# Unused matmuls in TensorE's waits of a gated cross-attention block, with all engines' orders planned anew

## The chip, the cores and the metric

The kernel runs on the eight cores of one Trainium2 chip. Each core computes four of the 32 batches with all the weights; no core talks to another. The time is the device time of the slowest core, in microseconds (us). Engines are named as in the profile: PE (TensorE), DVE (VectorE), ACT (ScalarE), POOL (GpSimd) and SP (SyncE, which issues most of the loads).

## What is computed

```python
def _mha(q_in, k_in, v_in, ..., mask):              # 16 heads of 16, D = 256
    q = (q_in @ wq + bq).reshape(Bq, Sq, NH, dh).transpose(0, 2, 1, 3)   # k and v alike
    scores = jnp.where(mask == 0, -1e9, jnp.einsum('bhqd,bhkd->bhqk', q, k) / math.sqrt(dh))
    out = jnp.einsum('bhqk,bhkd->bhqd', jax.nn.softmax(scores, axis=-1), v)
    return out.transpose(0, 2, 1, 3).reshape(Bq, Sq, Dm) @ wo + bo

def _L0_xattn_ref(x, encoder_output, ...):
    x = _ln(x + _mha(x, x, x, ..., tgt_mask), ln1_g, ln1_b)
    x = _ln(x + _mha(x, encoder_output, encoder_output, ..., src_mask), ln2_g, ln2_b)
    return _ln(x + jax.nn.relu(x @ ff_w1 + ff_b1) @ ff_w2 + ff_b2, ln3_g, ln3_b)

def _L0_ffn_ref(x, w_gate, w_up, w_down):           # weights to -1, 0, 1; activations to 8 bits
    return _bitlinear(jax.nn.silu(_bitlinear(x, w_gate)) * _bitlinear(x, w_up), w_down)

x = x + jnp.tanh(g_xattn[0]) * _L0_xattn_ref(_layernorm(x), ctx_1024, ...)
x = x + jnp.tanh(g_ffn[0]) * _L0_ffn_ref(_layernorm(x), w_gate, w_up, w_down)
```

x and ctx_1024 are 32 x 128 x 256, the hidden widths are 1024.

## The kernel before

A core works on two groups (g = 0 and 1) of two batches (b = 0 and 1) of 128 tokens each. The stages of a group are A (self-attention), B (cross-attention), C (feed-forward with relu) and E (gated feed-forward with ternary weights); Ap and Bp prepare A and B. A step is written g:stage.name with its batch and part, as in `0:B.scores.1.0`. The names are:

- T transposes the normalised activations on PE (lines 722 and 729), ACT copies them to hT (573). K, Q and V are the projections (687, with their bias at 695); ACT copies the high 16-bit part (975, 971), DVE computes the low part (1138, 1130), and SP sends Q and K in pieces to the stacked tiles stk_Q and stk_K (618; steps inK and inQ). DVE zeroes the rest of those tiles with four memsets (1070, the steps set.zero).
- smax computes the scores of four heads on PE (a mask product at 786 or 789, then 793) into one of two banks, and DVE takes the row maxima (1152). M transposes the 16 maxima of a batch on PE (803), ACT copies them to mT (997).
- scores computes the scores of eight heads on PE into the tile st, of which there is one (816 to 823). ACT takes the exponentials twice (990, 992), POOL their difference elo (1386). values multiplies them with V (838 to 841), DVE divides by the sum (1171, 1173).
- O transposes the result (851), W projects it (699, 687), DVE adds and takes statistics (1183, 1112), POOL the inverse root (1377), and N normalises (1191, 1199).
- C.T, C.F, C.F2, and E.TQ, E.GU (gate and up), E.DN (down) are the products of the two feed-forward parts. set.* are preparations that are made once: set.w puts a projection's weight columns in head order (half on ACT, 938, half on DVE, 1078), set.bv makes a product of a bias (ACT 945, PE 676, DVE 1082 to 1086), set.rows splits the bias vectors in two 16-bit parts (DVE 1074 and 1075; SP sends them to memory and back to the tile brows, 626 and 629), set.abs, mean, scale and clip make the weights of E ternary.

PE's products other than smax, st and av go to one of three banks lin_A, lin_B, lin_C. The order of all steps on each engine is a written table ORDER, the bank of each step another, BANK; both were made by a planner ahead of time. Each engine goes through its list and waits on semaphores: PE first for its bank to be drained, then for its data. Matmuls of 32-bit operands go through PE in two passes, each a row of its own in the trace.

Of the kernel before, what the change touches and what calls it, by code (L numbers as in the profile page):

```python
# [66 lines left out]
def evacuates(step):  # L67
# [7 lines left out]
    if step[0:2] == ("C", "F"):  # L75
# [39 lines left out]
        0:Ap.T 0:set.bv.0 0:Ap.Q 0:Bp.K 0:Ap.K 0:Ap.V 0:Bp.V 1:Ap.T 1:Ap.Q 1:Ap.K 1:Ap.V 0:A.smax.0.0  # L115
        0:A.smax.0.1 0:A.smax.0.2 0:A.smax.0.3 0:A.smax.1.0 0:set.bv.1 0:A.M.0 0:A.smax.1.1
        0:A.scores.0.0 0:A.smax.1.2 0:A.smax.1.3 0:set.mean.0 0:A.scores.0.1 0:A.M.1 1:A.smax.0.0
        1:A.smax.0.1 0:A.scores.1.0 1:A.smax.0.2 1:A.smax.0.3 1:Bp.V 0:A.scores.1.1 1:A.M.0
        0:A.values.0.0 0:A.values.0.1 1:A.smax.1.0 1:A.scores.0.0 0:A.O.0 0:A.W.0 0:A.values.1.0
        0:A.values.1.1 1:A.scores.0.1 1:A.smax.1.1 0:A.O.1 0:set.mean.1 0:A.W.1 1:A.values.0.0 1:Bp.K  # L120
        0:Bp.T 0:Bp.Q 1:A.smax.1.2 1:A.smax.1.3 1:A.M.1 1:A.scores.1.0 0:set.mean.2 1:A.values.0.1
        1:A.scores.1.1 0:B.smax.0.0 1:A.O.0 0:B.smax.0.1 1:A.values.1.0 0:B.smax.0.2 0:B.smax.0.3
        1:A.W.0 0:B.smax.1.0 0:B.M.0 1:A.values.1.1 0:B.scores.0.0 1:A.O.1 1:A.W.1 0:B.smax.1.1
        0:B.scores.0.1 0:B.values.0.0 1:Bp.T 0:B.smax.1.2 0:B.smax.1.3 1:Bp.Q 0:B.values.0.1 0:B.M.1
        0:B.O.0 0:B.W.0 0:B.scores.1.0 1:B.smax.0.0 1:B.smax.0.1 0:C.T.0 1:B.smax.0.2 0:B.scores.1.1
        1:B.smax.0.3 0:B.values.1.0 1:B.smax.1.0 1:B.M.0 0:C.F.0.1 1:B.smax.1.1 1:B.scores.0.0
        1:B.smax.1.2 0:B.values.1.1 0:C.F.0.0 0:B.O.1 1:B.smax.1.3 1:B.scores.0.1 0:B.W.1 1:B.values.0.0
        0:C.F2.0 1:B.M.1 1:B.values.0.1 0:C.T.1 1:B.scores.1.0 1:B.O.0 0:C.F.1.0 1:B.W.0 0:C.F.1.1
        0:E.TQ.0 1:B.scores.1.1 0:E.GU.0.0 0:C.F2.1 0:E.GU.0.1 0:E.GU.0.2 1:C.T.0 1:B.values.1.0
        1:B.values.1.1 0:E.GU.0.3 1:C.F.0.1 1:B.O.1 1:C.F.0.0 1:B.W.1 1:C.F2.0 0:E.TQ.1 0:E.DN.0.0  # L130
        0:E.DN.0.1 0:E.GU.1.0 1:C.T.1 0:E.GU.1.1 0:E.GU.1.2 1:C.F.1.0 1:C.F.1.1 0:E.GU.1.3 1:E.TQ.0
        0:E.DN.0.2 1:E.GU.0.0 1:E.GU.0.1 1:C.F2.1 1:E.GU.0.2 0:E.DN.1.0 0:E.DN.1.1 1:E.GU.0.3 0:E.DN.1.2
        1:E.TQ.1 1:E.GU.1.0 1:E.GU.1.1 1:E.GU.1.2 1:E.GU.1.3 1:E.DN.0.0 1:E.DN.0.1 1:E.DN.0.2 1:E.DN.1.0
# [16 lines left out]
        0:set.w.1 0:Ap.norm 0:Ap.N 0:set.rows 1:Ap.norm 0:set.w.4 0:set.w.5 0:set.w.0 0:set.bv.0 0:Ap.Q  # L150
        1:Ap.N 0:Ap.K 0:Ap.V 0:set.mask 0:Bp.V 0:set.zero.0 1:Ap.Q 0:set.zero.1 0:set.zero.2
        0:A.smax.0.0 0:A.smax.0.1 1:Ap.K 0:A.smax.0.2 0:Bp.K 0:A.smax.0.3 0:A.smax.1.0 0:A.smax.1.1
        0:set.bv.1 0:set.zero.3 0:A.smax.1.2 0:A.smax.1.3 1:A.smax.0.0 1:A.smax.0.1 0:set.mean.0 1:Ap.V
        1:A.smax.0.2 1:A.smax.0.3 0:set.gate 0:A.values.0.1 1:A.smax.1.0 1:Bp.V 0:A.O.0 0:A.W.0
        0:A.values.1.1 0:A.O.1 0:A.N.0 0:A.W.1 0:A.N.1 0:set.mean.1 1:A.smax.1.1 0:set.clip.0
        1:A.smax.1.2 1:A.smax.1.3 1:Bp.K 0:Bp.Q 0:set.mean.2 1:A.values.0.1 0:B.smax.0.0 0:B.smax.0.1
        1:A.O.0 0:B.smax.0.2 0:B.smax.0.3 1:A.W.0 1:A.values.1.1 0:B.smax.1.0 1:A.N.0 1:A.O.1 1:A.W.1
        0:B.smax.1.1 1:A.N.1 0:set.clip.1 1:Bp.Q 0:B.values.0.1 0:B.smax.1.2 0:B.smax.1.3 0:B.O.0
        0:set.clip.2 0:B.W.0 0:B.N.0 0:set.scales 1:B.smax.0.0 1:B.smax.0.1 1:B.smax.0.2 1:B.smax.0.3
# [1294 lines left out]
```

## Time and profile before

| | us |
|---|---|
| median of 3 runs (191.36 to 192.84) | 192.51 |
| the profiled execution's own time | 192.83 |
| its span, core 7, the slowest | 191.0 |
| PE busy, core 7 | 148.2 (78%) |
| DVE busy | 127.2 (67%) |
| ACT busy | 83.1 (43%) |
| POOL busy | 59.6 (31%) |

The span is counted from a core's first to its last instruction. The granted clock is the share of TensorE's full clock (2.4 GHz) that the throttle let through. Busy times of PE are modelled, as matmuls overlap; a busy engine is not always one at its peak.

### The profile page before, as it was taken

The numbers are of one execution on the slowest core, as the hardware profiler recorded it, in microseconds if no ns is written. First come the engines' busy times: TensorE is split into PE (matmuls) and PEld (weight loads), VectorE is DVE, ScalarE is ACT, GpSimd is POOL, SyncE is SP. The second block draws the span as 40 slices with busy tenths as digits, with TensorE's granted clock in tenths as the row PEclk, the third lists the DMA queues.
The fourth block names the chain that finished last, engine by engine and source line by source line (L and its number), as shares of the span: only waits on it lengthen the run. The fifth ranks groups of instructions, "written<-read, shape, count | busy, mean of one in ns | idle before, by whom it ended". The sixth has DMA issues, their size and how long they took to land.

```text
span 191.0 us, 3581 instructions; the slowest of 8 cores (185.4 to 191.0 us)
## 1 busy us (share of the span) xinstructions
PE 148.2 (78%) x1362; PEld 115.7 (61%) x1362; DVE 127.2 (67%) x322; ACT 83.1 (43%) x117; POOL 59.6 (31%) x63
## 2 busy tenths in 40 slices
PE   0027998687797876798883979999999999964882
PEld 0015876455585754676662759988969859732461
DVE  0381247886795688339566872688979979879841
ACT  2042226305457945842291172535432363262661
POOL 7495000000756510573551144451451121011000
PEclk9999999979999999669699699999999999999558
DMA  4855694938709501479105100000000000000001
GB/s 126 202 199 160 225 122 50 145 74 175 265 3 137 197 0 40 101 254 211 60 2 91 22 0 5 0 3 0 0 0 3 0 3 0 29 0 3 27 2 53
DMA packets 8025, 14.29 MB, mean 75 GB/s; under 512 B 1456, under 2 KB 6214, under 8 KB 7369
## 3 DMA queue, kind: packets, MB, share of 16 engines
q1 hardware_dynamic: 7398, 13.92, 31.2%
q10 hardware_dynamic: 611, 0.15, 0.6%
q8 instruction: 11, 0.18, 0.4%
q14 instruction: 5, 0.04, 0.1%
HBM read 9.34 MB, written 0.54 MB: 52 GB/s over the span
## 4 chain that ended last, share of the span: by engine, by line
PE 43%; DVE 16%; issue 15%; POOL 10%; ACT 8%; DMA 6%; SPq 1%; POOLq 0%; DVEq 0%; ACTq 0%
PE lin_C L687 10%; POOL elo L1386 7%; PE lin_B L687 7%; PE lin_A L687 4%; DMA late<-in_pairs 3%; DMA stk_K<-qk_AK 3%; ACT ehi L992 2%; PE lin_C L897 2%; PE lin_B L676 2%; POOL lrs L1377 2%; DVE nm_A L1152 2%; ACT e L990 2%; PE smax L793 2%; DVE h L1199 1%; PE st L823 1%
## 5 line engine op out<-in xcount | busy, mean ns | idle before, releaser
L1386 POOL TENSOR_TENSOR elo<-e,ehi 128x1024 f16<-128x1024 f32 x16 | 35.0, 2185 | 55.5 <-ACT ehi L992 55.5
L1377 POOL TENSOR_TENSOR lrs<-lve,neghalf 128x1 f32<-128x1 f32 (+1 forms) x18 | 10.9, 606 | 54.3 <-DVE lve L1122 54.3
L821 PE MATMUL st<-stk_Q,stk_K 128*128 128x128 f16 x128 | 18.6, 231 | 0.0
L1152 DVE TENSOR_REDUCE nm_B<-smax 128x4 f32<-128x512 f32 x16 | 10.7, 685 | 7.7 <-PE smax L793 7.6
L990 ACT ACTIVATE e<-st,xcol 128x1024 f32<-128x1024 f32 x8 | 8.9, 1116 | 15.8 <-PE st L823 15.8
L793 PEld LDWEIGHTS smax<-stk_K,stk_Q 128*128 128x128 f16 x128 | 10.6, 104 | 5.1 <-issue 1.7
L821 PEld LDWEIGHTS st<-stk_Q,stk_K 128*128 128x128 f16 x128 | 13.4, 104 | 0.2
L793 PE MATMUL smax<-stk_K,stk_Q 128*128 128x128 f16 x128 | 13.2, 228 | 0.0
L1152 DVE TENSOR_REDUCE nm_A<-smax 128x4 f32<-128x512 f32 x16 | 10.5, 685 | 3.5 <-PE smax L793 3.4
L990 ACT ACTIVATE e<-st 128x1024 f32<-128x1024 f32 x8 | 8.2, 1022 | 8.4 <-PE st L823 8.4
L838 PE MATMUL av<-vhi_all,ehi 128*128 128x17 f16 x128 | 11.0, 171 | 0.7 <-POOL elo L1386 0.6
L838 PEld LDWEIGHTS av<-vhi_all,ehi 128*128 128x128 f16 x128 | 10.2, 96 | 1.6 <-POOL elo L1386 1.1
L841 PE MATMUL av<-vhi_all,elo 128*128 128x17 f16 x128 | 11.0, 171 | 0.0
L729 PE MATMUL lin_C<-ident,h 128*128 128x128 f32 x8 | 1.7, 350 | 11.1 <-DVE h L1309 11.1
L841 PEld LDWEIGHTS av<-vhi_all,elo 128*128 128x128 f16 x128 | 10.0, 96 | 0.0
L823 PE MATMUL st<-mT_A,head_row 128*128 128x128 bf16 x64 | 9.8, 233 | 0.0
L687 PE MATMUL lin_B<-hT_C,w 128*128 128x128 f32 x64 | 9.3, 288 | 0.0
L816 PE MATMUL st<-mask_add,ident_huge 128*128 128x512 bf16 x16 | 6.6, 411 | 3.2 <-ACT ehi L992 2.8
L992 ACT ACTIVATE ehi<-st,xcol 128x1024 f16<-128x1024 f32 x8 | 8.9, 1108 | 0.0
L823 PE MATMUL st<-mT_B,head_row 128*128 128x128 bf16 x64 | 8.7, 229 | 0.0
L786 PE MATMUL smax<-mask_add,ident_huge 128*128 128x512 bf16 x16 | 6.5, 409 | 2.8 <-DVE nm_A L1152 1.7
L687 PEld LDWEIGHTS lin_B<-hT_C,w 128*128 128x128 f32 x64 | 8.4, 192 | 0.3
(263 smaller groups left out, 421.4 us busy)
## 6 DMA issues: line engine op xcount, KB each, us to landing
w<-in_ff_w SPq DMA_DIRECT2D x2, 1024.0 KB, 6.2
late<-in_pairs SPq DMA_DIRECT2D x2, 512.0 KB, 7.8
late<-in_w_gate SPq DMA_DIRECT2D x1, 1024.0 KB, 7.0
stk_Q<-qk_AQ SPq DMA_DIRECT2D x8, 128.0 KB, 4.1
stk_K<-qk_AK SPq DMA_DIRECT2D x8, 128.0 KB, 4.8
late<-in_w_up SPq DMA_DIRECT2D x1, 1024.0 KB, 8.5
stk_K<-qk_BK SPq DMA_DIRECT2D x8, 128.0 KB, 4.3
late<-in_w_down SPq DMA_DIRECT2D x1, 1024.0 KB, 6.6
```

The costliest lines, as they stand in the source:

```text
L687: mm = eng.matmul(dst, lhs(k), rhs(k), start=(start and k == 0), stop=(end and k == n_k - 1))
L793: mm = eng.matmul(bank[:, i * P:(i + 1) * P], stk[g, "Q"][:, h, tok], stk[g, "K"][:, h, tok], start=False, stop=True, skip_group_check=True)
L816: eng.matmul(st[:, k2 * 512:(k2 + 1) * 512], ident_huge[:, :], mbT.unsqueeze(1).to_broadcast([P, 4, P]), start=True, stop=True)
L821: eng.matmul(dst, stk[st_.g, "K"][:, h, tok], stk[st_.g, "Q"][:, h, tok], start=(s == "B"), stop=False, skip_group_check=True)
L823: mm = eng.matmul(dst, head_row[:, h, :], mT[s][:, b, :], start=False, stop=True, skip_group_check=True)
L838: eng.matmul(dst, high_e, vhi[s][st_.g][:, b, h, :], start=True, stop=False, skip_group_check=True)
L841: mm = eng.matmul(dst, low_e, vhi[s][st_.g][:, b, h, :], start=False, stop=True, skip_group_check=True)
L990: eng.activation(e32[:, (n - 1) % 2, :], st[:, :], ACT.Exp, scale=SCORE, bias=mask)
L992: eng.activation(ehi[:, (n - 1) % NE, :], st[:, :], ACT.Exp, scale=SCORE, bias=mask).then_inc(st_drained, 1)
L1152: eng.tensor_reduce(nm[s][:, b, 4 * part:4 * part + 4], smax[(turn - 1) % 2][:, :].rearrange("p (h k) -> p h k", h=4), AX_X, ALU.max, nega ...
L1377: eng.tensor_tensor(lrs[n][:, a:b], lve[n][:, a:b], neghalf[:, 0:b - a], ALU.pow).then_inc(ln_rstd[n], 1)
L1386: eng.tensor_tensor(elo[:, (k - 1) % NE, :], e32[:, (k - 1) % 2, :], ehi[:, (k - 1) % NE, :], ALU.subtract).then_inc(elo_ready, 1)
```

## The change

Two things are changed together. PE gets a new helper, `occupy`: behind the wait for its bank and ahead of the wait for its data, a step that stands in the table FILL issues so many matmuls of a 128x128 16-bit identity with that identity, broadcast to 512 columns, into the bank that the step itself fills. The step's own first matmul starts its accumulation anew, so nothing reads their result. There are 73 of them ahead of 35 steps. In smax and scores the wait for the bank is moved ahead of the waits for the data, to make room for it.

```diff
+FILL = """
+    0:Ap.T=2 1:Ap.T=4 0:Bp.K=3 1:Ap.Q=1 0:A.M.0=1 0:set.mean.0=2 0:A.values.1.0=1 1:Bp.K=1
+    1:A.smax.1.1=2 1:A.values.0.0=2 1:A.scores.1.0=3 0:set.mean.1=1 1:A.scores.1.1=1 0:B.smax.0.0=5
+    1:A.O.1=2 0:B.smax.1.1=1 1:A.W.1=3 0:B.scores.0.1=1 0:set.mean.2=4 0:B.M.1=8 0:B.W.0=1
+    1:B.smax.0.0=4 0:E.GU.0.2=1 1:B.O.1=1 1:C.T.1=1 0:E.GU.1.3=1 1:E.GU.0.2=3 0:E.DN.1.0=2
+    0:E.DN.1.1=1 0:E.DN.1.2=2 1:E.GU.1.1=1 1:E.GU.1.2=2 1:E.DN.0.0=2 1:E.DN.0.2=2 1:E.DN.1.2=1
+"""
...
+            def occupy(st_, bank):
+                for _ in range(FILL.get((st_.g, st_.step), 0)):
+                    eng.matmul(bank, identb[:, :], identb[:, :].unsqueeze(1).to_broadcast([P, 4, P]), start=True, stop=True)
...
                 bank, fill, drain, before, after = st_.job()
                 wait(eng, drain, before)
+                occupy(st_, bank[:, :])
                 eng.wait_ge(max_ready[s], G * st_.g + b + 1)
...
             def scores(st_, s, b, hf):
+                wait(eng, st_drained, count("scores", st_.g, st_.step, 0))
+                occupy(st_, st[:, 0:512])
                 if hf == 0:
                     eng.wait_ge(*st_.read((s, "M", b)))
...
                 tok = slice(b * P, (b + 1) * P)
-                wait(eng, st_drained, count("scores", st_.g, st_.step, 0))
...
 ORDER = {
...
     "POOL": """
-        0:set.const 0:Ap.norm 0:set.heads 0:set.spread 1:Ap.norm 0:A.scores.0.0 0:A.scores.0.1
+        0:set.const 0:Ap.norm 0:set.spread 1:Ap.norm 0:set.heads 0:A.scores.0.0 0:A.scores.0.1
```

The same call stands behind the bank's wait of the other steps of PE. The second thing is that ORDER, for all five engines, and BANK are new; of its 49 entries 29 name another bank. Every work step of before is still there, once. Line numbers of after lie some 7 to 22 higher.

ACT at the start of the program (hT_A is the transposed input of A, w_AQ and the like the projections' weights in head order, res_A is used as the bv step's buffer, qk_AQ is A's Q), before and then after:

```order
L573 ACTIVATE hT_A<-lin_C 128x512
L938 ACTIVATE w_AQ<-late 128x256
L938 ACTIVATE w_BK<-late 128x256
L938 ACTIVATE w_AK<-late 128x256
L938 ACTIVATE w_BQ<-late 128x256
L945 ACTIVATE res_A<-ones,bvcol 128x128 x2
L975 ACTIVATE qk_AQ<-lin_C 128x512
```

```order
L960 ACTIVATE w_AK<-late 128x256
L960 ACTIVATE w_AQ<-late 128x256
L580 ACTIVATE hT_A<-lin_B 128x512
L960 ACTIVATE w_BQ<-late 128x256
L997 ACTIVATE qk_AQ<-lin_C 128x512
L967 ACTIVATE res_A<-ones,bvcol 128x128 x2
```

Two weight copies moved ahead of hT_A, and the two others and the bv step's buffers are no longer all between hT_A and Q. PE follows suit: its bv product, which stood between the first transpose and Q, stands behind K. On DVE the bias split and the statistics of x moved ahead of the weight copies, and all four memsets ahead of the first row maximum; on SP the bias rows moved ahead of three pairs of weights.

PE where the second batch of group 0 in stage B gets its maxima, 0:B.M.1 (nm_B are the maxima, o_B the attention's result, lin_A to lin_C the banks), before and then after:

```order
L841 MATMUL av<-vhi_all,elo 128x17
L803 MATMUL lin_B<-identb,nm_B 128x128
L851 MATMUL lin_A<-ident,o_B 128x128 x2
L699 MATMUL lin_A<-brows,level 128x256
L687 MATMUL lin_A<-w_BVO,oT_B 128x256 x2
```

```order
L860 MATMUL av<-vhi_all,elo 128x17
L678 MATMUL lin_A<-identb 128x512 x8
L820 MATMUL lin_A<-identb,nm_B 128x128
L871 MATMUL lin_B<-ident,o_B 128x128 x2
L678 MATMUL lin_C<-identb 128x512
L713 MATMUL lin_C<-brows,level 128x256
L701 MATMUL lin_C<-w_BVO,oT_B 128x256 x2
```

Nothing moved here; the banks are others, and eight and one fills (line 678) are added.

ACT between the exponentials of group 1's first scores in stage A, before and then after (e and ehi are the exponentials, wuT and wdT the sums over a ternary weight, late<-late its scaling, hT_B the transposed input of B for group 0, qk_BK and qk_BQ its K of group 1 and Q of group 0):

```order
L992 ACTIVATE ehi<-st 128x1024
L953 ACTIVATE wuT,rs<-late 128x2048
L957 ACTIVATE late<-late,magic_col,sw 128x2048
L953 ACTIVATE wdT,rs<-late 128x2048
L573 ACTIVATE hT_B<-lin_B 128x512
L975 ACTIVATE qk_BK<-lin_A 128x512
L975 ACTIVATE qk_BQ<-lin_C 128x512
L990 ACTIVATE e<-st 128x1024
```

```order
L1014 ACTIVATE ehi<-st 128x1024
L979 ACTIVATE late<-late,magic_col,sw 128x2048
L580 ACTIVATE hT_B<-lin_C 128x512
L1012 ACTIVATE e<-st 128x1024
L1014 ACTIVATE ehi<-st 128x1024
L997 ACTIVATE qk_BK<-lin_A 128x512
L997 ACTIVATE qk_BQ<-lin_B 128x512
L1019 ACTIVATE mT_A<-lin_C 128x128
L975 ACTIVATE wuT,rs<-late 128x2048
```

The exponentials of 1:A.scores.0.1 moved ahead of the two copies, and the two sums behind them.

## Rows read from the trace of the kernel before

**Rows 1.** The cores: us from first to last instruction, mean granted clock

```profile
core 3: 185.4 us, clock 0.982
...
core 7: 191.0 us, clock 0.927
```

**Rows 2.** The page: chain that ended last, share of the span by engine

```profile
PE 43%; DVE 16%; issue 15%; POOL 10%; ACT 8%; DMA 6%; SPq 1%; POOLq 0%; DVEq 0%; ACTq 0%
```

**Rows 3.** Stretches of core 7: length, then busy time of engines, granted clock

```profile
core 7: us, PE busy (x) PEld busy (x) DVE busy (x) ACT busy (x) POOL busy (x), PEclk, DMA share, GB/s
36.80:40.20 3.40, 1.21 (x10) 0.65 (x10) 3.37 (x6) 0.00 (x0) 0.00 (x0) 1.00 0.72 77
40.20:43.60 3.40, 3.25 (x12) 2.19 (x13) 2.15 (x6) 0.28 (x1) 0.00 (x0) 0.50 0.33 89
...
101.90:105.30 3.40, 0.53 (x3) 0.30 (x3) 2.58 (x9) 0.28 (x1) 0.00 (x0) 0.96 0.83 137
...
112.00:168.00 56.00, 54.80 (x544) 46.57 (x542) 43.20 (x122) 24.07 (x36) 17.07 (x15) 1.00 0.01 4
```

**Rows 4.** Timeline of the start: start and length in us, engine, line, instruction

```profile
7.48 0.37 DVE L1078 COPY w_AK<-late 128x256 f32<-128x256 f32 x1 [7.48 <-DMA late<-in_pairs]
7.77 0.75 DVE L1112 BATCH_NORM_STATS2 lst<-x 128x6 f32<-128x256 f32 x2
...
9.92 1.03 DVE L1309 TENSOR_SCALAR h<-x,lmv,lrs 128x256 f32<-128x256 f32 x2 [0.92 <-POOL lrs L1377]
...
11.09 1.09 PE L729 MATMUL lin_C<-ident,h 128*128 128x128 f32 x4 [11.09 <-DVE h L1309]
11.11 1.00 DVE L1075 SCALAR_TENSOR_TENSOR e<-e 22x128 f16<-22x128 f32 x1
...
12.22 0.60 ACT L573 ACTIVATE hT_A<-lin_C 128x512 f32<-128x512 f32 x1 [6.92 <-PE lin_C L729]
...
14.31 0.64 ACT L938 ACTIVATE w_BQ<-late 128x256 f32<-128x256 f32 x1
...
15.58 2.07 PE L676 MATMUL lin_B<-w_AVO,res_A 128*128 128x256 f32 x4 [3.40 <-ACT res_A L945]
...
17.45 1.91 PE L687 MATMUL lin_C<-hT_A,w_AQ 128*128 128x256 f32 x4
```

**Rows 5.** Timeline, the first row maxima

```profile
33.35 1.99 PE L687 MATMUL lin_C<-w_AVO,hT_A 128*128 128x256 f32 x8
...
33.78 1.76 DVE L1070 MEMSET stk_K<- 64x2048 f32 x1 [0.48 <-issue]
...
35.76 0.38 PE L786 MATMUL smax<-mask_add,ident_huge 128*128 128x512 bf16 x1 [0.41 <-DMA stk_Q<-qk_AQ]
...
35.92 1.76 DVE L1070 MEMSET stk_Q<- 64x2048 f32 x1 [0.38 <-issue]
...
42.97 0.31 PE L803 MATMUL lin_A<-identb,nm_A 128*128 128x128 bf16 x1
```

**Rows 6.** DMA issues by line: size and median us from issue to landing

```profile
late<-in_pairs SPq DMA_DIRECT2D x2, 512.0 KB, 7.8
```

**Rows 7.** Timeline, a mask product of 512 columns and the matmul behind it

```profile
45.11 0.38 PE L786 MATMUL smax<-mask_add,ident_huge 128*128 128x512 bf16 x1
...
45.33 0.39 PE L793 MATMUL smax<-stk_K,stk_Q 128*128 128x128 f16 x4
```

**Rows 8.** Timeline of PE at 0:B.M.1

```profile
104.33 0.22 PE L803 MATMUL lin_B<-identb,nm_B 128*128 128x128 bf16 x1 [2.61 <-DVE nm_B L1162]
```

**Rows 9.** The long stretch on core 0, columns as in rows 3

```profile
112.00:168.00 56.00, 53.99 (x517) 45.42 (x517) 43.36 (x127) 23.97 (x37) 15.84 (x15) 1.00 0.01 4
```

**Rows 10.** Timeline from 1:A.scores.0.1 on PE to its exponentials on ACT

```profile
63.30 0.38 PE L816 MATMUL st<-mask_add,ident_huge 128*128 128x512 bf16 x1
...
70.74 0.60 ACT L573 ACTIVATE hT_B<-lin_B 128x512 f32<-128x512 f32 x1 [2.69 <-PE lin_B L729]
...
70.85 1.22 DVE L1100 TENSOR_SCALAR late<-late 128x2048 f32<-128x2048 f32 x1
...
74.16 1.02 ACT L990 ACTIVATE e<-st 128x1024 f32<-128x1024 f32 x1
```

More of the change, by code:

```diff
@@ L114 @@
     "PE": """
[L115 to L133, printed above, removed]
+        0:Ap.T 0:Ap.Q 0:Ap.K 0:set.bv.0 0:Ap.V 0:Bp.V 1:Ap.T 0:Bp.K 1:Ap.K 1:Ap.Q 0:A.smax.0.0
@@ new lines @@
+        0:A.smax.0.1 0:A.smax.0.2 0:A.smax.0.3 0:A.smax.1.0 0:A.M.0 0:A.smax.1.1 0:A.scores.0.0
+        0:A.smax.1.2 0:A.smax.1.3 1:Ap.V 0:A.scores.0.1 0:set.bv.1 0:A.M.1 0:A.values.0.0 0:A.scores.1.0
+        0:set.mean.0 0:A.values.0.1 1:A.smax.0.0 1:A.smax.0.1 0:A.scores.1.1 1:A.smax.0.2 1:A.smax.0.3
+        1:Bp.V 1:A.M.0 1:A.smax.1.0 1:A.scores.0.0 0:A.O.0 0:A.values.1.0 0:A.values.1.1 0:A.W.0
+        1:A.scores.0.1 0:A.O.1 0:A.W.1 1:Bp.K 1:A.smax.1.1 0:Bp.T 1:A.smax.1.2 1:A.smax.1.3 0:Bp.Q
@@ new lines @@
+        1:A.M.1 1:A.values.0.0 1:A.scores.1.0 0:set.mean.1 1:A.values.0.1 1:A.O.0 1:A.scores.1.1
+        0:B.smax.0.0 0:B.smax.0.1 1:A.values.1.0 0:B.smax.0.2 0:B.smax.0.3 1:A.W.0 0:B.smax.1.0 0:B.M.0
+        1:A.values.1.1 0:B.scores.0.0 1:A.O.1 0:B.smax.1.1 1:A.W.1 0:B.smax.1.2 0:B.scores.0.1
+        0:set.mean.2 1:Bp.T 0:B.values.0.0 1:Bp.Q 0:B.smax.1.3 0:B.values.0.1 0:B.M.1 0:B.O.0 0:B.W.0
+        0:B.scores.1.0 1:B.smax.0.0 1:B.smax.0.1 0:B.scores.1.1 0:C.T.0 1:B.smax.0.2 1:B.smax.0.3
@@ L149 @@
     "DVE": """
[L150 to L159, printed above, removed]
@@ new lines @@
+        0:A.smax.1.1 1:Ap.K 0:A.smax.1.2 0:A.smax.1.3 0:set.bv.1 1:Ap.V 1:A.smax.0.0 1:A.smax.0.1
+        0:set.mean.0 0:A.values.0.1 1:A.smax.0.2 1:A.smax.0.3 1:Bp.V 1:A.smax.1.0 0:set.gate 0:A.O.0
+        0:A.values.1.1 0:A.W.0 0:A.O.1 0:A.N.0 0:A.W.1 0:A.N.1 1:A.smax.1.1 1:A.smax.1.2 1:A.smax.1.3
+        1:Bp.K 0:Bp.Q 0:set.clip.0 0:set.mean.1 1:A.values.0.1 0:B.smax.0.0 0:B.smax.0.1 1:A.O.0
+        0:B.smax.0.2 0:B.smax.0.3 1:A.W.0 1:A.values.1.1 0:B.smax.1.0 1:A.O.1 1:A.N.0 1:A.W.1 1:A.N.1
@@ L771, in scores_max @@
                 g = st_.g
+                turn = count("smax", g, st_.step, 0)
+                bank = smax[turn % 2]
+                wait(eng, smax_drained, turn - 1)
+                occupy(st_, bank[:, :])
                 if quad == 0:
@@ L781, in scores_max @@
                 tok = slice(b * P, (b + 1) * P)
-                turn = count("smax", g, st_.step, 0)
-                bank = smax[turn % 2]
-                wait(eng, smax_drained, turn - 1)
                 if s == "A":
@@ L873, in beside @@
                 wait(eng, drain, before)
+                occupy(st_, bank[:, :])
                 if kind == "F2":
```

76 lines of the change are left out of this document (47 added, 29 removed).

## The prediction

> **What bounds the kernel now.** I read the cores' list first [rows 1]: all eight run the same program, core 7 is the slowest with 191.0 us, core 3 the fastest with 185.4, and the order of the spans nearly follows the granted clock (0.927 against 0.982). So I read core 7, and ask of each stretch whether PE is busy, waiting, or slow. The chain that ended last [rows 2] is PE for 43% and "issue" or other engines for the rest: PE is the largest part, and not all of it. Stretches of busy time [rows 3] then split the program in four. From 112 to 168 us PE is busy for 54.80 of 56 us at clock 1.00: only less PE work helps there. Before 112 us and after 168 us PE waits for others, and there the clock falls to its lower level (0.50 of full, 1.2 GHz instead of 2.4) five times (near 40, 78, 91, 105 and 177 us), each time behind a stretch in which PE did little: two of them are shown, 1.21 of 3.40 us busy before the fall at 40.2, and 0.53 of 3.40 before that at 105. The fourth part is the start: PE's first transpose begins at 11.09 us, its stream only at 15.58 [rows 4].
>
> **The start.** In before, VectorE's first instruction waits for the weight pair until 7.48 us, and the statistics of x (7.77), which is loaded ahead of the pair on the same queue, stand behind that wait [rows 4]. After: the bias split (1.00 us for its longer operation, about 1.2 in all) and those statistics come ahead of the weight copies. When the pair lands, two copies of 0.37 are left (to 8.3) and the normalisation of 1.03 us: the transpose starts near 9.4 instead of 11.09. ScalarE before: hT_A 12.22 to 12.82, four weight copies to 14.95, two small ones of the bv step, then PE's bv product at 15.58 and only at 17.45 the first projection Q [rows 4]. After: the two copies that Q and K need stand ahead of hT_A, in its wait for the transpose, and Q follows hT_A: 9.4 + 1.09 (transpose) + 0.60 + 0.2 = 11.3. Q is 6.1 us earlier. The bv product comes later in a full stream, and the eight fills ahead of 1:Ap.T, 0:Bp.K and 1:Ap.Q stand where PE has no wait: 8 x 0.22 = 1.8 us given back. 1:Ap.V (1.99 us [rows 5]) goes behind the first row maxima.
>
> The next in line is VectorE. Before, the first row maximum needs two of the four zeroing memsets; the second ends at 35.54, PE starts at 35.76, a third memset (1.76) holds VectorE until 37.7, the fourth comes later still, and the first max transpose M is made at 42.97 [rows 5]. After, all four memsets stand ahead of the maxima, in the time in which PE makes the projections. PE's stream before the maxima was 35.3 - 15.58 = 19.7 us; less 2.0, plus 1.8, from 11.3 on, it ends near 31. VectorE still has two memsets behind Bp.K's copy and reaches the first maximum near 33, the fourth near 36.5: M near 37 instead of 42.97. The loads do not stop this: the bias rows' transfers, which wait for VectorE's split and for each other, now stand ahead of three weight pairs on SP's queue, so these are issued near 8.5 us by my estimate, but the first that PE needs from them is the bv product near 18, and such a load took 7.8 us [rows 6]. Ends of the term: -6.1 (all kept) and 0 (all lost in later waits). I take **-5**: everything that follows is released by engines, not by a date.
>
> **The clock.** A fill is one 16-bit matmul of 512 columns. Its nearest row is the mask product of the row maximum: from its start to the next matmul's 45.11 to 45.33, 0.22 us at the full clock [rows 7]. 73 fills are 16.1 us of PE. They stand in four of the five idle stretches: 2+3+1+1+5 around 78, 2+1+3+1+4 around 91, 8 ahead of 0:B.M.1 (before: a wait of 2.61 us, then the transpose [rows 8]; 8 x 0.22 = 1.76 fits), and 3+2+1+2 ahead of 177. The stretch before 40.2 gets none, only another order. What the clock costs follows from the cores: the time at half clock is twice the missing share, 2 x 0.073 x 191.0 = 27.9 us on core 7 and 2 x 0.018 x 185.4 = 6.7 on core 3; 21.2 us more of it go with 5.6 us more span [rows 1], 0.26 us each (PE stands waiting in part of it). All of core 7's is then worth 7.4 us. Ends: -7.4 and 0; four of five stretches, **-5**.
>
> The row says more on the clock: on cores 0 and 7 alike it is granted in full through 112 to 168 us, with all eight cores in their dense part [rows 3, 9]. The Trainium skill ("TensorE: Matmul & The Clock Gate", section "Seeing it yourself") speaks against adding matmuls on all cores: it says that from three cores of a die with dense matmuls on, a current limiter takes that die's clock to 13/16. The trace does not agree; by that rule the 56 us would be 69, as the estimate of 16/13 gives, and the sum 13 us higher.
>
> **What the fills cost.** A fill stands behind its step's wait for the bank and ahead of the wait for the data. For the maxima and the scores the bank's wait was moved up for it; PE went through both waits before the step anyway, so that move itself costs nothing. Beside the eight at the start and the two ahead of 0:Ap.T (PE idle), 63 are left. Four stand in the dense part (0:E.GU.0.2, 1:B.O.1, 1:C.T.1, 0:E.GU.1.3) and cost 4 x 0.22 = 0.9. The other 59 are 13.0 us in places with waits; the work that covers them is what PE waits for there (VectorE's maxima and normalisation, ScalarE's exponentials), and where that comes early each costs its 0.22. Ends: 0.9 and 13.9. I take a sixth of the 59, as most waits in before are longer than their fills: **+3**.
>
> **The rest of the order.** The second place on ScalarE: before, the scores 1:A.scores.0.1 were issued from 63.30 on, but their exponentials start at 74.16, behind two sums of a ternary weight, hT_B (70.74 to 71.34), and the two copies qk_BK and qk_BQ, of which the last waits for PE's projection Q [rows 10]. The one score buffer is held all that time. After, the exponentials follow hT_B, 74.16 - 71.34 = 2.8 us earlier against it, and VectorE's clip (two operations like that of 1.22) goes behind the last row maxima. Against it stands bv.1: its product is now behind 0:A.scores.0.1 on PE, its three small operations ahead of the next maxima on VectorE, which can wait up to 2 us. Ends -2.8 and +2; I take **-2**, nearer to the row on the buffer.
>
> **Sum.** 191.0 - 5 - 5 + 3 - 2 = 182.0 us of span. The profiled execution took 192.83, 1.8 more than its span and 0.3 more than the median of 192.51, so I forecast **183.8 us**. The bounds together: 191.0 - 6.1 - 7.4 + 0.9 - 2.8 + 1.8 = 177.4 at one end, 191.0 + 13.9 + 2 + 1.8 = 208.7 at the other.
>
> **Rivals.**
> One gain is lost. (a) The early start goes into VectorE's waits before 60 us; against it: VectorE was busy 3.37 of 3.40 us behind 36.8 [rows 3], so work brought forward relieves it; for it: bv.1 and the second group's maxima stand behind PE's values steps now. (b) The fills do not do what they are for: the clock still falls as often, at other places; for it: the eight cores, with one order, have quite different mean clocks [rows 1], so a fall does not hang on the order alone; against it: the fills stand in the emptiest stretches. Either gives 183.8 + 5 = 188.8. Both together give 193.8, no change that can be told.
> (c) All fits better than I dare to take: -6.1, -7.4, +1.5, -2.8: 178.0.
> (d) Slower: PE becomes the bound at the fills. If what it waits for is there, each costs 0.22 on its path. 59 of them on the path instead of ten give 10.8 more, 194.6. It decides when nearly all fall on the path, and the wait of 2.61 us ahead of eight of them speaks against.
> (e) Slower: the clock gives way in the dense part because all eight cores do more. At the half clock for 10 of the 56 us it would add 5 us, for 25 about 12, 196. The rows at 1.00 speak against. (The rule of the Trainium skill cited above would give its 13 us, 197.)
>
> **Chances.** Forecast, 179.5 to 187.5: 0.58. (a) or (b) alone, to 190.5: 0.20. Both: 0.07. (c): 0.08. (d) 0.04, (e) 0.03. About 1% (1.9 us) is what a measurement here can tell from no change: faster 0.58 + 0.20 + 0.08 = 0.86, same 0.07, slower 0.07. The range 178 to 191 leaves out both-lost, slower, and the lower half of (c), some 0.18.
>
> **What would show it.** Start right: PE's first projection near 11 us, M of the first unit near 37. Clock right: a mean clock over 0.97 on the slowest core, no half-clock stretch near 0:B.M.1 and behind 1:E.TQ.1. Fills right: the waits that remain behind them at 0:B.M.1 and 0:B.smax.0.0 are short but not zero; if the step's own work starts with no wait at all, they were too many. Order right: exponentials of 1:A.scores.0.1 right behind hT_B. The forecast is wrong if the maxima of the second group start no earlier than before (50 us), or if PE's dense part grows beyond 58 us.

## The result and the profile after

The change made the kernel faster: the ratio to before is 0.971, with a 95% interval of 0.966 to 0.977, so 187.0 us against the 192.5 of before (0.9713 x 192.5). The forecast was 183.8: the sign and the range hold, the middle is 3.2 us too low. Two of the five executions of the changed kernel, 199.9 and 201.0 us, had two cores of one die at a mean clock of 0.84 to 0.86; such executions, which the kernel before has too, are left out of all ratios here.

The cores' list of the changed kernel, fastest and slowest, answers to [rows 1]:

```profile
core 2: 179.9 us, clock 1.000
core 3: 185.0 us, clock 0.979
```

The slowest core now has the clock that only the fastest had, and the spans lie further apart (5.1 us) than the clocks explain: core 3's missing share is 2 x 0.021 x 185.0 = 7.8 us at half clock, which can cost at most half of that. PE's share of the chain that ended last went from 43% [rows 2] to 60%, and the chain no longer goes through a DMA:

```profile
PE 60%; issue 13%; DVE 12%; ACT 8%; POOL 5%; POOLq 0%; DVEq 0%; ACTq 0%
```

Stretches of core 3, columns as in [rows 3]:

```profile
33.60:37.00 3.40, 1.15 (x12) 0.57 (x9) 3.37 (x4) 0.78 (x2) 0.00 (x0) 1.00 0.31 77
37.00:40.40 3.40, 3.17 (x17) 1.84 (x18) 2.42 (x6) 0.28 (x1) 0.00 (x0) 0.52 0.74 128
108.00:164.00 56.00, 54.95 (x535) 46.41 (x533) 41.64 (x127) 24.02 (x36) 18.06 (x17) 1.00 0.01 4
171.00:174.00 3.00, 3.00 (x10) 1.26 (x9) 1.72 (x5) 2.16 (x4) 0.00 (x0) 0.56 0.07 25
```

Two of the five falls of the clock are left on this core: the one behind the first row maxima, whose wait got no fills, and the one behind 1:E.TQ.1. Those near 78, 91 and 105 us are gone. The dense part runs at clock 1.00 as before, so rival (e) did not come.

Then I followed the slowest core's lead over the slowest core of before from place to place. The first row below is the transpose M of the first unit, which was at 42.97 [rows 5]; the next two are the eight fills ahead of 0:B.M.1 and its transpose, which was at 104.33 [rows 8]. Timeline of PE, columns as in [rows 4]:

```profile
39.47 0.29 PE L820 MATMUL lin_A<-identb,nm_A 128*128 128x128 bf16 x1
...
95.19 1.89 PE L678 MATMUL lin_A<-identb 128*128 128x512 bf16 x8
97.64 0.23 PE L820 MATMUL lin_A<-identb,nm_B 128*128 128x128 bf16 x1 [0.56 <-DVE nm_B L1184]
```

The lead is 3.5 us at M and 6.7 at 0:B.M.1. At the transpose 0:C.T.0 (first row here, of before on core 7; last row below, of after on core 3) it is 4.6, and at the end of the span 6.0. So some 2 us that were already won are lost between 0:B.M.1 and 0:C.T.0:

```profile
110.71 0.41 PE L722 MATMUL lin_A<-ident,h 128*128 128x128 f32 x2 [0.91 <-DVE kd L1106]
```

After, all engines at that place:

```profile
102.91 0.55 POOL L1399 TENSOR_TENSOR lrs<-lve,neghalf 128x1 f32<-128x1 f32 x1 [9.28 <-DVE lve L1144]
...
103.56 2.41 DVE L1221 SCALAR_TENSOR_TENSOR h<-res_B,lrs,ln_all 128x256 f32<-128x256 f32 x1
103.56 2.13 POOL L1408 TENSOR_TENSOR elo<-e,ehi 128x1024 f16<-128x1024 f32 x1
...
106.07 0.41 PE L737 MATMUL lin_A<-ident,h 128*128 128x128 f32 x2 [1.47 <-issue]
```

VectorE's last operation of the normalisation 0:B.N.0 takes 2.41 us. It starts at the same moment as POOL's difference elo, both behind the end of lrs, and ends 0.28 us after elo. On all eight cores it takes 2.40 or 2.41 us, and PE waits for it ahead of 0:C.T.0 (the row names "issue"; without the collision that wait is gone, as a run below shows). Before, the same operation on core 7 stood clear of elo, which came 1.3 us later. Counted from the transpose 0:B.M.1, elo now starts 0.9 us sooner (5.92 us behind it, 6.83 before) and the operation 0.4 later (5.92, 5.50 before). Its sister of group 1 met an elo in the kernel before. DVE and POOL of before:

```profile
109.83 0.48 DVE L1199 SCALAR_TENSOR_TENSOR h<-res_B,lrs,ln_all 128x256 f32<-128x256 f32 x1 [0.51 <-POOL lrs L1377]
...
111.16 2.13 POOL L1386 TENSOR_TENSOR elo<-e,ehi 128x1024 f16<-128x1024 f32 x1 [1.43 <-ACT ehi L992]
...
126.31 2.12 POOL L1386 TENSOR_TENSOR elo<-e,ehi 128x1024 f16<-128x1024 f32 x1
126.44 2.27 DVE L1199 SCALAR_TENSOR_TENSOR h<-res_B,lrs,ln_all 128x256 f32<-128x256 f32 x1 [0.51 <-POOL lrs L1377]
```

The 2.27 at 126.44 lies in the dense part, where PE had other work. The profile of before thus showed both the mechanism and its price.

### The profile page after: what moved, and what is told of

It reads as the page before. It is cut to its first block, busy times and chain, and to the rows that moved or that the text cites. A ratio compares the mean times of both kernels' runs of the same rounds, so it can differ in the third digit from the quotient of the medians.

```text
span 185.0 us, 3700 instructions; the slowest of 8 cores (179.9 to 185.0 us)
## 1 busy us (share of the span) xinstructions
PE 156.4 (85%) x1435; PEld 118.3 (64%) x1435; DVE 125.7 (68%) x322; ACT 83.3 (45%) x117; POOL 61.0 (33%) x63
## 4 chain that ended last, share of the span: by engine, by line
PE 60%; issue 13%; DVE 12%; ACT 8%; POOL 5%; POOLq 0%; DVEq 0%; ACTq 0%
PE lin_C L701 12%; PE lin_A L701 7%; PE lin_B L701 7%; PE smax L809 3%; PE st L841 3%; PE st L839 3%; ACT ehi L1014 2%; ACT e L1012 2%; PE smax L805 2%; PE lin_B L909 2%; PE lin_A L678 2%; PE smax L802 1%; PE lin_A L909 1%; PE st L834 1%; POOL brows L1362 1%
## 5 line engine op out<-in xcount | busy, mean ns | idle before, releaser
L1408 POOL TENSOR_TENSOR elo<-e,ehi 128x1024 f16<-128x1024 f32 x16 | 34.1, 2129 | 49.1 <-ACT ehi L1014 48.9
L1399 POOL TENSOR_TENSOR lrs<-lve,neghalf 128x1 f32<-128x1 f32 (+1 forms) x18 | 11.4, 634 | 50.6 <-DVE lve L1144 50.4
L839 PE MATMUL st<-stk_Q,stk_K 128*128 128x128 f16 x128 | 16.9, 219 | 0.5 <-ACT ehi L1014 0.5
L839 PEld LDWEIGHTS st<-stk_Q,stk_K 128*128 128x128 f16 x128 | 12.5, 98 | 1.2 <-ACT ehi L1014 0.6
L678 PE MATMUL lin_B<-identb 128*128 128x512 bf16 x21 | 6.5, 403 | 5.9 <-POOL brows L1362 5.1
L701 PE MATMUL lin_C<-hT_C,w 128*128 128x128 f32 x64 | 9.3, 288 | 0.0
L841 PE MATMUL st<-mT_A,head_row 128*128 128x128 bf16 x64 | 8.9, 219 | 0.0
L701 PEld LDWEIGHTS lin_C<-hT_C,w 128*128 128x128 f32 x64 | 8.4, 192 | 0.2
```

What stands on the lines that cost most here:

```text
L678: eng.matmul(bank, identb[:, :], identb[:, :].unsqueeze(1).to_broadcast([P, 4, P]), start=True, stop=True)
L701: mm = eng.matmul(dst, lhs(k), rhs(k), start=(start and k == 0), stop=(end and k == n_k - 1))
L839: eng.matmul(dst, stk[st_.g, "K"][:, h, tok], stk[st_.g, "Q"][:, h, tok], start=(s == "B"), stop=False, skip_group_check=True)
L841: mm = eng.matmul(dst, head_row[:, h, :], mT[s][:, b, :], start=False, stop=True, skip_group_check=True)
L1399: eng.tensor_tensor(lrs[n][:, a:b], lve[n][:, a:b], neghalf[:, 0:b - a], ALU.pow).then_inc(ln_rstd[n], 1)
L1408: eng.tensor_tensor(elo[:, (k - 1) % NE, :], e32[:, (k - 1) % 2, :], ehi[:, (k - 1) % NE, :], ALU.subtract).then_inc(elo_ready, 1)
```

## The experiments

Ratios are to the kernel before, measured on the same chip in the same job; in us they are taken of 192.4. The theory: order and fills both count, and what misses from the forecast went into two new waits, the collision on VectorE and the bias rows at the start. The rivals: the order does it all, or the fills do.

### The two parts apart

`e1_order_only`: the table of fills is empty.

```diff
-    0:Ap.T=2 1:Ap.T=4 0:Bp.K=3 1:Ap.Q=1 0:A.M.0=1 0:set.mean.0=2 ...
...
```

> The change with an empty FILL table: all orders and banks new, no unused matmul. Theory 1 (order and fills both count, as forecast: start -5, rest of the order -2, fills -5 for the clock and +3 for their cost): about 192.5 - 7 = 185.5 by the forecast's own terms, but since the whole change gave only 187, the order must have lost some: 188 to 190, with the granted clock of the slowest core below 0.96 and half-clock stretches again near 75, 90 and 100 us. Theory 2 (the order does it all, fills only cover time that is waited anyway): 186 to 187.5, no slower than the whole change, clock no matter. Theory 3 (the fills do it all): 192 or more.

`e2_fills_only`: the changed kernel with ORDER and BANK of before; FILL stays. One line of many:

```diff
-        0:set.const 0:Ap.norm 0:set.spread 1:Ap.norm 0:set.heads 0:A.scores.0.0 0:A.scores.0.1
+        0:set.const 0:Ap.norm 0:set.heads 0:set.spread 1:Ap.norm 0:A.scores.0.0 0:A.scores.0.1
```

> The fill table of the change put on the orders and banks of before: same steps, same counts. Theory 1 (fills worth about -2 net, the clock's -5 against their own +3): 190 to 191, mean clock of the slowest core above 0.96. Theory 2 (order does it all): 192.5 or more, up to 3 us more where the fills stand in places that this order leaves without waits. Theory 3 (fills do it all): 187.

The order alone: 0.9815 (0.969 to 0.994), 3.6 us. Its clocks are 0.92 to 0.96, worse than before. The fills alone made the old order slower: 1.022 (1.014 to 1.030), 4.2 us, more than any of the theories had it, although the clock rose to 0.97 to 0.99. So the fills do not do it all: they need the order, and the order without them gives two thirds of the gain. That the fills add to the new order is not settled by these times, as the intervals of the order alone and of the change (0.966 to 0.977) overlap; the pair without the collision, below, settles it. The cores of the order alone:

```profile
core 2: 185.2 us, clock 0.924
core 3: 185.7 us, clock 0.952
core 4: 180.4 us, clock 0.953
core 5: 187.6 us, clock 0.925
```

Cores 2, 3 and 5 are the three slowest, and the three on which the normalisation met elo (2.43 us; 0.48 on the others). With the fills alone it is seven of eight cores; the one without it has 188.9 us, the others 191.9 to 193.8. So the collision does not belong to the new order. It goes with the clock: in the kernel before, the change and the seven runs here without a wait of POOL, the collision comes on each of the 50 cores whose clock is full from 0:B.M.1 to the normalisation, and on none of the 22 that spend 3.4 to 6.1 us of that stretch at the lower level. On those elo comes 1.0 to 1.8 us behind the operation. What keeps PE's clock full there, the fills above all, brings the two together. DVE and PE of core 1 of the fills alone:

```profile
109.29 2.44 DVE L1222 SCALAR_TENSOR_TENSOR h<-res_B,lrs,ln_all 128x256 f32<-128x256 f32 x1 [0.51 <-POOL lrs L1400]
```

```profile
112.12 0.41 PE L738 MATMUL lin_A<-ident,h 128*128 128x128 f32 x2 [3.28 <-DVE kd L1129]
```

### The collision taken away

`e10_norm_first`: POOL's elo of 0:B.scores.1.0 waits for 0:B.N.0. `e12_order_norm` and `e13_fills_norm` are the two kernels above with the same wait.

```diff
                     wait(eng, av_filled, k - NE)
+                    if (g, s, b, hf) == (0, "B", 1, 0):
+                        eng.wait_ge(ln_out[2], 1)
                     eng.tensor_tensor(elo[:, (k - 1) % NE, :], ...
```

> The whole change, and POOL's difference elo of 0:B.scores.1.0 waits until VectorE has finished the normalisation 0:B.N.0. In the change both start at the same time, and VectorE's operation of 128x256 takes 2.41 us in place of 0.48, on all eight cores; before it did not meet elo. 0:C.T.0 on PE waits for it (1.47 us). Theory 9 (this collision took what the rest of the order should have given): the operation takes 0.5 us, C.T.0 starts 1.5 to 2 us earlier, time 185. Rival (elo comes 0.5 us later, and what waits for it, 0:B.values.1.0, is the next to be late; or C.T.0 was not on the path): 186.5 to 187.5 with C.T.0 earlier all the same.

0.9523 (0.944 to 0.960), 183.2 us: a greater gain than the 185 expected. All engines of core 7, the slowest, at the same place:

```profile
102.67 0.55 POOL L1399 TENSOR_TENSOR lrs<-lve,neghalf 128x1 f32<-128x1 f32 x1 [9.29 <-DVE lve L1144]
...
103.32 0.48 DVE L1221 SCALAR_TENSOR_TENSOR h<-res_B,lrs,ln_all 128x256 f32<-128x256 f32 x1
...
104.20 0.39 PE L737 MATMUL lin_A<-ident,h 128*128 128x128 f32 x2
104.31 2.12 POOL L1410 TENSOR_TENSOR elo<-e,ehi 128x1024 f16<-128x1024 f32 x1 [1.09 <-DVE h L1221]
```

The operation takes 0.48 us, elo is 0.8 us later, and PE has no wait for that. This core came to 0:B.M.1 0.2 us ahead of core 3 above; it comes to 0:C.T.0 1.9 ahead (106.07 to 104.20) and to its end 3.4 ahead (181.6 against 185.0). The rest is the clock: no core falls behind 1:E.TQ.1 any more, all have 0.989 or better. That this fall hung on the collision is argued, not shown.

> The new orders without any fill, with the wait of POOL for 0:B.N.0. In the new order alone three of eight cores met the collision, and these were the three slowest (185.2, 185.7, 187.6 against 180.4 to 184.3). Theory 9 (the collision is what the slowest core lost): no core above 184.5, time 186 to 186.8 against 188.2. Rival (the clock's falls, 0.92 to 0.96 without fills, set the slowest core): 188, whatever C.T.0 does.

0.9677 (0.961 to 0.975), 186.2 us, and the slowest span 183.7 against 187.6: as expected. The intervals of the order with and without the collision overlap a little; the traces, in which no core has the slow operation and the spans are 180.9 to 183.7, carry the reading. Another cause can be put aside here: the three slow cores of the order alone also had some 11 us at the lower clock in the tail, from 174 us on; five cores of this run have that too, and theirs are 180.9 to 182.6 us. Against `e10_norm_first`, which has the fills (0.944 to 0.960), the intervals lie apart: on the new order the fills are worth 3.0 us.

> The fills on the old orders, with the wait of POOL for 0:B.N.0. The fills alone made the old orders 2.2% slower, and seven of eight cores met the collision there (2.44 us for the operation; the core without it was 188.9 us long, the others 191.9 to 193.8). Theory 9 (the collision is the greater part of that loss): all cores near 189 to 190, time 191.5 to 192.5, no slower than before by more than 0.5%. Rival (the fills' own 0.22 us each, where this order has no wait): 195 to 196 as without the wait.

1.010 (1.006 to 1.014): half-way between the theory and its rival, and its interval touches that of the run without the wait. By the middles the collision was 1.2% of the 2.2. Of the rest the traces show this much: the first M is 1.1 us later than before (mean of the cores), behind the fills of the start, and the end 1.9. That all of it is the fills' own time is argued, not shown.

### The start

`e6_start_order`: no fills; the new orders up to 0:A.scores.0.0 on PE (and 0:A.scores.0.0 on ACT, 0:A.smax.1.1 on DVE, 1:Ap.inK on SP, 0:set.heads on POOL), then the steps that are left in before's order and banks, with set.mean.0 in lin_C.

> No fills. The orders of the change up to 0:A.scores.0.0 on PE and the like places of the other engines; behind that the orders of before (one step, set.mean.0, in another bank). Theory 7 (the start is worth 5 us and stays; the rest of the new order is worth nothing or less without the fills): 192 - 5 = 187, which is faster than the new order alone (188.2). Rival (the rest of the order is worth the forecast's 2 us): 190 or more, slower than the new order alone.

0.9815 (0.971 to 0.993), 3.6 us, the same as the whole new order. So by the middles the start is worth 3.6 and not 5, and with the collision on three cores the rest of the new order is worth nothing without fills. The interval (1.4 to 5.6 us) holds the 187 of the theory and the 190 of its rival, so the time alone decides between neither. The traces say more: the first M comes 5.7 us earlier than before (mean of the cores), the third, by which the same steps are done in both, 2.6, and the end 3.2. What the first M gains too much is 1:Ap.V and bv.1, which now stand behind it.

Where the start's gain stops shows in the timeline of core 3 of the changed kernel:

```profile
5.88 0.73 DVE L1134 BATCH_NORM_STATS2 lst<-x 128x6 f32<-128x256 f32 x2
...
8.97 1.12 PE L744 MATMUL lin_B<-ident,h 128*128 128x128 f32 x4 [2.82 <-DVE h L1331]
...
10.65 0.43 SPq L606 DMA_DIRECT2D w_AVO<-in_pairs  x1
...
10.77 2.07 PE L701 MATMUL lin_C<-hT_A,w_AQ 128*128 128x256 f32 x4 [0.69 <-ACT hT_A L580]
...
13.08 1.88 POOL L1390 COPY brows_qk<-brows 128x1024 f16<-128x1024 f16 x1 [4.94 <-DMA brows<-brow]
...
15.02 0.40 PE L709 MATMUL lin_C<-level,brows_qk 128*128 128x256 f16 x1 [2.18 <-POOL brows_qk L1390]
```

The projection starts at 10.77 as forecast, but in its middle stands its own bias product, which needs the bias rows through POOL's copy: PE waits 2.18 us. On core 2 the copy starts at 10.73 and PE does not wait; its first M is 3.5 us earlier than core 3's. Three kernels went at this.

`e3_k_ahead`: K's first half ahead of Q's bias.

```diff
+                    ahead = s == "A" and g == 0
...
+                        if ahead and name == "Q" and m == 0:
+                            bank_k, _, drain_k, before_k, _ = Step(g, ("Ap", "K")).job()
+                            wait(eng, drain_k, before_k)
+                            eng.wait_ge(u_apart[1], DC)
+                            products(bank_k[:, 0:T], lambda c: wp[s, "K"][:, c, 0:P],
+                                     lambda c: src[:, c, :], DC, end=False)
```

> The whole change, and the first half of K's product of group 0 (two products of 32-bit operands into K's own bank) is issued ahead of Q's first bias product, which on core 3 waited 2.18 us for the bias rows. Theory 4 (part of the start's gain is lost in that wait, on the cores where the rows land late): the wait falls to under 0.5 us, Q and K together end about 2 us earlier on those cores, the slowest core's span falls by 1.5 to 2.5 us and the time to 184.5 to 185.5; the spread of the spans (179.9 to 185.0) narrows. Rival (VectorE's maxima of the first scores take up whatever the start gives): 187, the first maxima no earlier.

`e4_warm_start`: more fills ahead of the first transpose and of Q.

```diff
-    0:Ap.T=2 1:Ap.T=4 0:Bp.K=3 ...
+    0:Ap.T=9 1:Ap.T=4 0:Bp.K=3 ...
...
+    ... 1:E.DN.1.2=1 0:Ap.Q=2
```

> The whole change with nine fills in place of two ahead of 0:Ap.T (PE waits there from 4.9 to 9.0 us) and two ahead of 0:Ap.Q. Theory 5 (the half clock of the start, until 19.8 us on the slowest cores and 14.6 to 17 on the others, costs the slowest core 2 to 3 us): the clock is at full near 11 us on all cores, the projections end 2 to 3 us earlier, time 184.5 to 185.5. Rival (the bias rows set the start: a faster PE only waits longer for them, and the clock falls again in that wait): 186.5 to 187.5, with a wait of 3 us or more inside Q on the slowest cores.

0.972 (0.963 to 0.981) and 0.973 (0.965 to 0.982): no gain over the change's 0.971 from either, and the times are those of the rivals. PE of core 5 with K ahead, then of core 3 with the warm start:

```profile
15.23 0.28 PE L709 MATMUL lin_C<-level,brows_qk 128*128 128x256 f16 x1 [1.17 <-POOL brows_qk L1398]
...
18.88 1.13 PE L690 MATMUL lin_C<-w_AVO,res_A 128*128 128x256 f32 x4 [1.31 <-DVE qk_AQ L1168]
```

```profile
10.68 1.13 PE L700 MATMUL lin_C<-hT_A,w_AQ 128*128 128x256 f32 x4
14.37 0.39 PE L708 MATMUL lin_C<-level,brows_qk 128*128 128x256 f16 x1 [2.56 <-POOL brows_qk L1389]
```

With K ahead the wait is 1.17 us, not under 0.5, and a new one of 1.31 stands behind it; the latest first M comes at 38.3 us in place of 39.5, though that rival had it no earlier. With the warm start the product takes 1.13 us at the full clock in place of 2.07, but the wait is longer (2.56, not the 3 of the rival), and behind it the clock is at the lower level again: the next products take 1.91 us each.

`e5_no_start_fills`: seven fills of the start taken out.

```diff
-    0:Ap.T=2 1:Ap.T=4 0:Bp.K=3 1:Ap.Q=1 ...
+    0:Ap.T=2 1:Ap.Q=1 ...
```

> The whole change without the four fills ahead of 1:Ap.T and the three ahead of 0:Bp.K, where PE has no wait (in the run with an empty table 0 there, and the time from 0:Ap.V to 1:Ap.Q was 8.6 us against 10.1). Theory 6 (fills cost 0.22 each where nothing covers them, and only there): the start is 1.5 us shorter at the first scores' M, and the time 185.5. Rival (VectorE's memsets or the first maxima follow the calendar and not PE): the same 187, with 1.5 us more wait at the first maxima. Second rival (they keep the clock up): a fall of the clock near 30 us on most cores gives it back, 187.

0.976 (0.968 to 0.984), no gain. The time from 0:Ap.V to 1:Ap.Q, from start to start, fell from 9.8 us (not the 10.1 that I had read) to 8.8 on six cores, 1.0 and not 1.5; the wait ahead of 1:Ap.Q, which the fills had shortened, takes the rest. The slowest, core 2 with 186.0 us, was one with late rows (its Q ends at 17.1 us) and with falls of the clock near 75 and 106 us, the second at 0:C.T.0, behind the collision. So most of the price that I had set for these fills is there where they stand, but the slowest core does not show it.

### More fills, and everything together

`e8_free_banks`: 31 fills ahead of a step's wait for its bank, into a bank that nobody uses then, and six each ahead of 0:C.T.0 and 1:A.O.0 in the table FILL.

```diff
+FREE = """
+    0:A.smax.0.2=8 0:A.smax.0.3=3 1:E.TQ.1=4 1:E.GU.1.0=3 1:E.DN.0.1=3 1:E.GU.1.3=3 0:E.DN.1.0=4 1:E.DN.0.2=3
+"""
...
+                for _ in range(FREE.get((st_.g, st_.step), 0)):
+                    spare = st[:, 0:512] if what == "A" else smax[0][:, :]
+                    if what != "A":
+                        eng.wait_ge(smax_drained, 32)
+                    eng.matmul(spare, identb[:, :], identb[:, :].unsqueeze(1).to_broadcast([P, 4, P]), start=True, stop=True)
```

> The whole change, and 43 more fills at places where it has none: 8 and 3 ahead of the bank's wait of 0:A.smax.0.2 and 0.3, into the score tile that is still free there; 6 each ahead of 0:C.T.0 and 1:A.O.0; 20 in the tail behind 160 us into a bank of smax, which nobody uses any more. Theory 8 (the two falls that remain on the slowest cores, near 33 and 167 us, cost 0.9 and 1.3 us): clock above 0.99 on all cores, slowest core 183, time 185. Rival (the start alone separates the cores, and the tail is set by VectorE): clock above 0.99, time 186.5 to 187. Second rival (fills that hold PE beyond their wait): slower than 187.

0.9605 (0.951 to 0.970), 184.8 us, as expected: every core has 0.998 or more, the slowest 182.6 us. So the two falls that were left cost the slowest core about 2 us. The collision is still there, 2.40 or 2.41 us on all eight.

`e11_norm_and_banks`: this and the wait of `e10_norm_first`, without the six fills ahead of 0:C.T.0.

> The wait of POOL for 0:B.N.0 and the extra fills in free banks together (those ahead of 0:C.T.0 left out, as that wait is gone). Theory 10 (the two are independent: one takes 1.8 us from the path of all cores, the other evens out the clock of the slowest): clock 0.99 or more on all cores, slowest span 179.5 to 180.5, time 181.5 to 182.5, below the 183.3 of the wait alone. Rival (without the late C.T.0 the clock no longer falls behind 160 us, so the extra fills have nothing left to do): 183 to 183.5. Second rival (the extra fills now hold PE): above 183.5.

0.950 (0.944 to 0.956), 182.8 us, the best of all and better than both kernels. The slowest and the fastest core:

```profile
core 5: 179.9 us, clock 1.000
...
core 7: 177.5 us, clock 1.000
```

The intervals with and without the extra fills overlap (0.950 and 0.952), so what they add to the wait is not settled by the times; the slowest core's span is 180.2 to 181.7 us in the four executions without them and 179.9 to 180.9 in the six with them. In this run each of the eight cores takes 141.9 us from its first M to its end, so all that tells them apart is when the first M comes, 35.6 to 38.0 us. In `e8_free_banks` that time is 143.8 to 144.0 on each, in the change 143.9 on the three cores without a fall of the clock before the end and 145.1 to 146.8 on the others, in `e10_norm_first` 142.0 on the one core without a fall: the collision costs 1.9 us on every core, and what the other cores of the change lose beyond it goes with the clock.

`e14_all`: this with K ahead and the warm start.

> As the run with the wait of POOL and the fills in free banks, and also nine fills ahead of 0:Ap.T, two ahead of 0:Ap.Q, and the first half of K's product ahead of Q's bias. Theory 11 (with everything behind the start evened out, the start's differences between the cores, 34.8 to 39.1 us at the first M, now show in the time): first M at 34 to 37 us on all cores, time 180.5 to 181.5. Rival (the rows' landing still sets the start of the slowest core, as in the runs with each of the two alone): the same time as without them, 182.

0.955 (0.947 to 0.962): no gain, the expectation fell. Four cores are 1.4 to 3.1 us faster than in the run above (175.8 to 176.3 us), but cores 3 and 5 have 180.8 and 180.5. DVE and PE of core 3:

```profile
16.39 0.39 DVE L1117 COPY w_BQ<-late 128x256 f32<-128x256 f32 x1 [5.39 <-DMA late<-in_pairs]
...
17.83 0.69 DVE L1177 SCALAR_TENSOR_TENSOR qk_AQ<-lin_C,qk_AQ 128x512 f16<-128x512 f32 x1
...
18.57 1.35 PE L694 MATMUL lin_C<-w_AVO,res_A 128*128 128x256 f32 x4 [2.45 <-DVE qk_AQ L1177]
```

VectorE waits for the next weight pair, which SP could issue only behind the bias rows, and the low part of Q stands behind that copy. With the waits ahead of it shortened, the pair sets the start of the cores on which it lands late: on core 0 it is issued at 9.44 us and its copy starts at 12.76, on core 3 issued at 9.76 and copied at 16.39. Behind the first M all eight cores take 141.9 us, as in the run above. That taking the rows' wait out of SP's way would help was not tried.

## Why the prediction came out as it did

| term of the sum, us | forecast | measured |
|---|---|---|
| start | -5 | -3.6 alone; in the change 3.5 earlier at the first M of the slowest core |
| rest of the order | -2 | 0 with the collision, -2.7 without (0.9815 to 0.9677) |
| clock and fills, -5 and +3 | -2 | -2.0 with the collision (0.9815 to 0.9713), -3.0 without (0.9677 to 0.9523) |
| together | -9 | -5.5; without the collision -9.2 |

Of the differences between two runs only the -3.0 stands on intervals that lie apart; the others hold for the middles. That the last -9.2 meets the forecast's -9 is partly luck: the start gave 1.4 less than its term, the order and the fills 0.7 and 1.0 more than theirs.

**The step that failed is the sum of "The clock" and "The rest of the order", which puts at nothing what a faster PE behind 0:B.M.1 sets off on the other engines.** The mechanism named for the order came as told: in the changed kernel the exponentials of 1:A.scores.0.1 follow hT_B at once. ACT of core 3:

```profile
67.61 0.60 ACT L580 ACTIVATE hT_B<-lin_C 128x512 f32<-128x512 f32 x1 [5.51 <-PE lin_C L744]
68.10 1.02 ACT L1012 ACTIVATE e<-st 128x1024 f32<-128x1024 f32 x1
```

The eight fills did what they were for as well, as the clock did not fall there. But the one bound on the other side of the order was the "+2" of bv.1, and the loss was the collision at 0:B.N.0: 3.7 us between 0.9713 and 0.9523, the falls of the clock that came with it included. POOL's list there is the old one, and on VectorE three short operations of 0.14 to 0.20 us (set.scales) moved ahead of the normalisation; the meeting comes with the clock and not with the list, as the old order with fills has it too. Of all that the prediction read, no row was of a DVE operation beside elo.

**The start** failed in two sentences. "The first that PE needs from them is the bv product near 18" is wrong: Q's bias product needs the rows, 2.18 us late on the slowest core, and the loads behind them are issued from 10.25 us on there, not 8.5. And "less 2.0" booked 1:Ap.V as gained, though it only moves behind the first maxima, into a stretch in which PE is nearly full. The landmark "M near 37" holds on six cores (36.0 to 37.5) and not on the two slowest (39.0 and 39.5).

**The clock** came as far as the places with fills go: 0.979 on the slowest core, no half clock near 0:B.M.1 there; on core 6 it fell at 103.5 us, at 0:C.T.0 behind the collision. It fell behind 1:E.TQ.1 all the same on four cores, where I had counted it as covered: 1:E.TQ.1 itself and 1:E.GU.1.0 have no fills, the others stand behind a step's wait for its bank, and much of PE's waiting in the tail is that wait. With fills ahead of it the fall is gone. The price of 0.26 us per us of half clock was too high for those two cores, which differ by 1.7 us already at their first M: behind it they differ by 3.9 us, for some 18 us at the lower clock, 0.21 each. One fall can cost more: in the change, cores 1 and 7, with the tail's fall, take 145.1 and 145.2 us from the first M to the end, cores 0, 2 and 4, without it, 143.9, so 3.4 us at the lower clock cost 1.2.

**The fills' cost**, +3: the wait that remains behind those of 0:B.M.1 is 0.56 us, as forecast. Those of 0:B.smax.0.0 left none; PE goes straight on:

```profile
77.95 1.24 PE L678 MATMUL smax<-identb 128*128 128x512 bf16 x5
79.03 0.38 PE L805 MATMUL smax<-xrow,huge_row 128*128 128x512 bf16 x1
```

By my own sign they were too many there. But later waits give it back: with the collision gone, core 0 takes 64.6 us from its first M to 0:C.T.0 with the fills and 66.3 without them, where the clock fell twice on the way. Fills do not have to stand where the wait is, only ahead of one. The four in the dense part, which I had priced in full at 0.9, do not show either: from 1:B.scores.0.0 to 1:C.F2.1 core 3 takes 49.3 us in the change and 49.2 in the order alone.

**The sign I had named for a wrong forecast misled.** The maxima of the second group start at 51.0 us on core 3, later than the 50 of before, and yet the time fell: the values and 1:Ap.V now stand ahead of them, so the place in the list is not the same amount of work done.

**Rivals.** The 188.8 of (a) or (b) is nearer to the time than the forecast, but by luck in part: the start lost to the bias rows and not to VectorE's waits, the falls that were left came at two of the old places, and the collision stood in no rival. (d) came on the old order alone, where the fills cost 1.0% with the collision taken away.

## What to carry to other kernels

When an order changes, also look for operations of VectorE and POOL that can now start at the same moment, even where nothing was moved: here one such meeting on the path of PE cost 1.9% of the time, and the profile of before showed its price in a harmless place. The meeting came just where PE had been made faster, so it is worth asking what else a saved wait moves. Filling matmuls raised the clock on either order, but gained time only on the one that had waits for them; on the other the same table cost 2.2%, 1.0% without the collision. A step brought forward is worth what its latest input allows, so each operand of each of its instructions, the bias too, is to be followed back to its load.
